# Two row scatters and two powers on GpSimd, in another order, in the experts' loop of a one-core transformer block

## The chip, the cores and the metric

The kernel runs on one core of a Trainium2 chip. A core has TensorE (PE, matmuls), VectorE (DVE), ScalarE (ACT), GpSimd (POOL) and SyncE (SP), each with an instruction stream of its own; they meet only through semaphores. The metric is the device time of one execution in microseconds (us), the median of several runs.

## The reference, cut to what matters

Input is (8, 256, 128), which is 2048 tokens of 128 channels in fp32. Twelve layers of attention without a softmax, a layer norm, one attention block with a softmax and a gate, and then a mixture of eight experts, which is where the change lies:

```python
x = _ln(src + attn, n1_g, n1_b); xr = x.reshape(-1, d)
top_v, top_i = jax.lax.top_k(xr @ moe_gate_w + moe_gate_b, 2)
wts = jax.nn.softmax(top_v, axis=-1)
chosen = jnp.max(top_i, axis=-1)                       # one expert a token
def expert(W1, B1, G, Bt, W2, B2, rsc):
    hh = xr @ W1 + B1                                  # 128 -> 256
    hh = jax.nn.gelu(_ln(hh, G, Bt), approximate=False)
    return (hh @ W2 + B2) * rsc + xr                   # 256 -> 128
sel = outs of the chosen expert
moe = sel * jnp.sum(wts, axis=-1, keepdims=True)
y = _ln(x + moe, n2_g, n2_b)                           # end of the block
out = _layernorm(src + y)                              # last norm of the program
```

Each token thus needs three norms after its expert's first product: of the 256 hidden values, of the sum of its row and the expert's output, and of the last residual sum. Each of them needs one reciprocal square root of a variance.

## The kernel before, in words

Until about 350 us of the profiled execution the kernel computes the twelve layers, the attention block and the routing. Then GpSimd scatters the 2048 token rows into a DRAM buffer `sorted_rows`, so that each tile of 128 rows has one expert. Tiles are padded, which gives 22 of them, and the experts' loop takes two at a time: `NPAIR = 11` pairs, m = 0 to 10. Padding rows carry a row number beyond the output, and the last scatter drops them.

The loop is written out by hand on each engine, and no scheduler changes the order; what sets it is the order of the code and the waits in it. For pair m:

- SP loads the pair's rows into XS (L511). PE turns them (L1040), ACT copies the turned rows (L1101, `copy_x`), PE multiplies by W1 (L1051, L1052).
- DVE takes mean and sum of squares of the hidden values into MVX (L1382, called from `hidden_statistics`), and turns the latter into a variance in VEX (L1645). POOL raises VEX to the power -0.5 (L643), which gives RSX. DVE makes the shift NBX from it (L1664), ACT normalises (L1264), PE turns the result (L1063), ACT applies the gelu (L1275), PE multiplies by W2 (L1074, L1076).
- DVE adds the row and the weighted output into FT (L1653), takes statistics (L1382 into MV3) and the variance VE3 (L1658; the profile prints VE). POOL raises VE3 to -0.5 (L647), which gives RS3 (printed as RS). DVE subtracts the mean (L1676) and then scales by RS3 and adds the residual (L1682). This is `block_sum`.
- DVE takes statistics of that sum (L1382 into the upper half of MVX) and the variance (L1669 into the upper half of VEX). POOL raises it to -0.5 in the same instruction as the hidden variance of a later pair (L643). DVE makes NBX (L1664), ACT normalises in place in FT (L1284, `output_rows`), and POOL scatters the two tiles of 128 rows to the output by two indirect DMAs (L652, `scatter_rows`).

One iteration i of each engine therefore works on several pairs. On DVE iteration i is: statistics of the hidden values of pair i+1, variance of the block sum of pair i-2, hidden variance of pair i+1, weighted sum of pair i-1, NBX(i), block sum of pair i-1. On POOL iteration i is: RSX(i), the power over both of those variances; RS(i-1), the power of the weighted sum; and the two scatters of pair i-3. RSX(i) needs the two variances that DVE wrote behind the block sum of pair i-2; the block sum of pair i-1 needs RS(i-1). FT has four buffers, so that DVE's weighted sum of pair m waits until pair m-4 has been stored.

What DVE does in one iteration, and what it waits for, stands in this order in the program of before (its rows are the same in the changed program; `sum_rstd` is the semaphore of RS, `hidden_and_block_rstd` that of RSX):

```order
L1664 SCALAR_TENSOR_TENSOR NBX<-MVX,RSX 128x4 [waits hidden_and_block_rstd]
L1676 SCALAR_TENSOR_TENSOR STK<-STK,MV,ROWS 128x128 [waits sum_mean_variance]
L1676 SCALAR_TENSOR_TENSOR STK<-STK,MV,ROWS 128x128
L1682 SCALAR_TENSOR_TENSOR STK<-STK,RS,ARENA 128x128 [waits block_sum_steps,sum_rstd]
L1682 SCALAR_TENSOR_TENSOR STK<-STK,RS,ARENA 128x128
L1382 BN_STATS MVX<-STK 128x6 [waits block_sum_steps]
L1382 BN_STATS MVX<-PS 128x6 [waits hidden_done]
L1669 TENSOR_SCALAR VEX<-MVX 128x2 [waits block_mean_variance]
L1645 TENSOR_SCALAR VEX<-MVX 128x2 [waits hidden_statistics]
```

The two waits on POOL's results stand on the first and the fourth row; the two rows at the end write what POOL's next RSX reads.

Of the kernel before, what the change touches and what calls it, by code (L numbers as in the profile page):

```python
# [8 lines left out]
u32 = mybir.dt.uint32  # L9
# [4 lines left out]
P = 128  # L14
B, T, C = 8, 256, 128
TT = T // P
NT = B * TT
# [16 lines left out]
NPAIR = NS // 2  # L34
NFT, NLD = 4, 2
RW = 2 * C + 4
CEPS, CSW, CROW = 2 * C, 2 * C + 1, 2 * C + 2
# [23 lines left out]
def build(nc, x_d, lw_d, lb_d, fw, consts, out_d):  # L61
    ctx = ExitStack()
    with ctx:
# [3 lines left out]
        def sem(name):  # L67
            return ctx.enter_context(nc.semaphore(name))
# [73 lines left out]
        def late_piece(n):  # L142
            la[0] += n
            return late[:, la[0] - n:la[0]]

        X2T = arena[:, 2 * NT * P:3 * NT * P]
        XS = arena[:, 0:2 * NPAIR * RW].rearrange("p (m k c) -> p m k c", m=NPAIR, k=2)
        FT = late_piece(NFT * 2 * C).rearrange("p (u k c) -> p u k c", u=NFT, k=2)
# [64 lines left out]
        out_rows = out_d.rearrange("b t c -> (b t) c")  # L213
# [138 lines left out]
        s_os = [sem(f"output_rows_stored_{u}") for u in range(NFT)]  # L352
# [163 lines left out]
        def _(pool):  # L516
# [50 lines left out]
            for i in range(4):  # L567
                k, c = flat(KF)[:, cols(i)], cols(i)
# [67 lines left out]
            def hidden_and_block_rstd(i):  # L636
                u = i % 2
                k = slice(0 if i + 1 < NPAIR else 2, 4 if i >= 2 else 2)
                if i + 1 < NPAIR:
                    pool.wait_ge(s_vex, i + 2)  # L640
                if i >= 2:
                    pool.wait_ge(s_vel, i - 1)
                nc.gpsimd.tensor_tensor(RSX[:, u, k], VEX[:, u, k], NH[:, k], ALU.pow).then_inc(s_rsx, 1)  # L643

            def sum_rstd(m):
                pool.wait_ge(s_ve3, m + 1)
                nc.gpsimd.tensor_tensor(RS3[:, m % 2], VE3[:, m % 2], NH[:, 0:2], ALU.pow).then_inc(s_rs3, 1)  # L647

            def scatter_rows(m):
                pool.wait_ge(s_f4, m + 1)  # L650
                for k in range(2):
                    nc.gpsimd.indirect_dma_start(out_rows, bass.IndirectOffsetOnAxis(XS[:, m, k, CROW:CROW + 1].bitcast(u32), 0), FT[:, m % NFT, k, :],  # L652
                                                 None, bounds_check=NT * P - 1, oob_is_err=False).then_inc(s_os[m % NFT], 16)

            for i in range(-1, NPAIR + 2):
                hidden_and_block_rstd(i)
                if 0 <= i - 1 < NPAIR:
                    sum_rstd(i - 1)
                if 0 <= i - 3 < NPAIR:
                    scatter_rows(i - 3)  # L660
            scatter_rows(NPAIR - 1)

        @block.tensor
        def _(pe):
# [1092 lines left out]
```

## Time and profile before

| | |
|---|---|
| time, median of 3 runs | 439.36 us (438.03 to 440.47) |
| the profiled execution's own time | 439.09 us |
| its span, first to last instruction | 436.6 us |
| mean granted TensorE clock | 0.955 |
| busy over the span: PE, DVE, ACT, POOL | 87%, 61%, 47%, 29% |
| experts' loop, first RSX of POOL to the end | about 375 to 436.6 us |

In the page's row of POOL, a slice of the span is about 10.9 us; the last four slices read 8, 8, 8 and 5 tenths, and the share over the whole span says nothing of them. In the rows below each row of the timeline has the start in us from the span's start, the busy time in us, the engine, the line, the operation, what it writes and reads, and in brackets how long the engine was idle just before and what ended that.

### The profile page before, as it was taken

To read this page: it belongs to the slowest core of one execution; us is meant where nothing else is said; L and a number is where in the kernel's file an instruction comes from. 1 tells how busy PE (TensorE), PEld (TensorE's weight loads), DVE (VectorE), ACT (ScalarE), POOL (GpSimd) and SP (SyncE) were. 2 spreads that over 40 slices of the span, in tenths; PEclk is the share of its full clock that TensorE was granted. 3 is DMA by queue.
4 is the path that set the end of the run, shared out by engine and by line. 5 is a ranking of instruction groups with operands and counts; after the bars stand their busy time and mean duration, and the time that the engine had idled before them with its cause. 6 is when DMAs were issued, how large, how long until landed. Compare 5 with 4: busy or idle time off the path is not lost.

```text
span 436.6 us, 9460 instructions
## 1 busy us (share of the span) xinstructions
PE 379.6 (87%) x3327; PEld 271.3 (62%) x3327; DVE 267.0 (61%) x594; ACT 206.7 (47%) x426; POOL 126.1 (29%) x168
## 2 busy tenths in 40 slices
PE   5999999999999999787989999999998817787740
PEld 5799999999999999635334444444446503575530
DVE  0544344443444435747889999999748980388870
ACT  2233433324333243277118777877675110488850
POOL 8840000000000000336211111111415076158885
PEclk9899999999999999998999999999999966999965
DMA  5342244432344371017951333333000025610000
GB/s 159 90 177 110 86 163 177 177 121 74 160 177 177 128 240 68 2 43 183 363 193 23 78 78 80 77 75 75 22 10 0 2 98 152 182 35 38 31 25 5
DMA packets 36281, 45.36 MB, mean 104 GB/s; under 512 B 6225, under 2 KB 29361, under 8 KB 35996
## 3 DMA queue, kind: packets, MB, share of 16 engines
q1 hardware_dynamic: 34780, 41.80, 30.0%
q0 software_dynamic: 1472, 3.18, 2.0%
q8 instruction: 17, 0.28, 0.3%
q14 instruction: 12, 0.10, 0.1%
HBM read 18.52 MB, written 26.84 MB: 104 GB/s over the span
## 4 chain that ended last, share of the span: by engine, by line
PE 69%; DVE 11%; POOL 7%; issue 6%; ACT 4%; DMA 1%; POOLq 0%; ACTq 0%; SPq 0%; DVEq 0%
PE PS L873 8%; PE PS L952 6%; PE PS L724 6%; PE PS L743 5%; PE PS L748 5%; PE PS L710 5%; PE PS L761 5%; PE PS L767 5%; PE PS L885 4%; PE PS L857 4%; POOL out L652 4%; DVE NM L1443 2%; PE PS L880 2%; POOL RSX L643 2%; PE PS L734 2%
## 5 line engine op out<-in xcount | busy, mean ns | idle before, releaser
L1101 ACT ACTIVATE ARENA<-PS 128x512 f32<-128x512 f32 (+2 forms) x99 | 58.7, 595 | 107.3 <-PE PS L724 42.5
L1222 ACT ACTIVATE PT<-PS 128x512 f32<-128x512 f32 x128 | 69.8, 601 | 39.9 <-PE PS L952 39.5
L1443 DVE TENSOR_REDUCE NM<-PS 128x4 f32<-128x1024 f32 x66 | 78.1, 1211 | 4.3 <-PE PS L857 3.7
L555 POOL TENSOR_SCALAR VE<-MV 128x4 f32<-128x4 f32 x4 | 0.8, 196 | 154.3 <-DVE MV L1382 154.2
L885 PE MATMUL PS<-XT,IDN 128*128 128x512 f32 (+1 forms) x72 | 34.2, 606 | 10.0 <-issue 10.0
L873 PE MATMUL PS<-PT,VS 128*32 128x256 f32 x512 | 40.9, 391 | 0.2 <-ACT PT L1222 0.2
L1345 DVE TENSOR_TENSOR ARENA<-PS,IDN 128x512 f32<-128x512 f32 x24 | 16.6, 692 | 38.2 <-PE PS L748 38.2
L952 PE MATMUL PS<-STK 51*128 51x256 bf16 x256 | 36.0, 272 | 1.5 <-ACT PT L1222 0.5
L1354 DVE COPY ARENA<-PS 128x512 f32<-128x512 f32 x22 | 15.2, 692 | 26.8 <-PE PS L767 26.8
L1340 DVE TENSOR_TENSOR ARENA<-PS,MASK 128x512 f32<-128x512 f32 x24 | 15.6, 687 | 23.9 <-PE PS L735 23.8
L885 PEld LDWEIGHTS PS<-XT,IDN 128*128 128x128 f32 x72 | 13.3, 201 | 23.0 <-issue 22.4
L584 POOL CAST SH<-SHF 16x128 bf16<-16x128 f32 x16 | 4.5, 281 | 78.9 <-DVE SHF L1454 78.9
L857 PE MATMUL PS<-STK 48*128 48x256 bf16 x264 | 25.9, 274 | 0.0
L724 PE MATMUL PS<-ARENA 128*128 128x128 f32 x192 | 25.8, 290 | 0.0
L952 PEld LDWEIGHTS PS<-STK 51*128 51x128 bf16 x256 | 15.7, 94 | 14.4 <-ACT PT L1222 8.9
L748 PE MATMUL PS<-ARENA 128*128 128x128 f32 x192 | 24.4, 280 | 0.0
L743 PE MATMUL PS<-ARENA 128*128 128x136 f32 x192 | 24.3, 279 | 0.1
L710 PE MATMUL PS<-ARENA 128*128 128x128 f32 x176 | 24.4, 281 | 0.0
L724 PEld LDWEIGHTS PS<-ARENA 128*128 128x128 f32 x192 | 23.8, 202 | 0.0
L652 POOL DMA_INDIRECT out<-STK,ARENA x22 | 22.1, 1005 | 5.5 <-issue 5.5
L743 PEld LDWEIGHTS PS<-ARENA 128*128 128x128 f32 x192 | 23.1, 190 | 0.3 <-DVE ARENA L1340 0.3
L748 PEld LDWEIGHTS PS<-ARENA 128*128 128x128 f32 x192 | 22.7, 191 | 0.0
(228 smaller groups left out, 735.3 us busy)
## 6 DMA issues: line engine op xcount, KB each, us to landing
sorted_rows<-PT SPq DMA_DIRECT2D x20, 780.0 KB, 4.5
ARENA<-in_lw SPq DMA_DIRECT2D x12, 321.0 KB
STK<-key_rows SPq DMA_DIRECT2D x18, 192.0 KB, 3.2
STK<-query_rows SPq DMA_DIRECT2D x18, 192.0 KB, 3.7
ARENA<-sorted_rows SPq DMA_DIRECT2D x22, 130.0 KB, 2.1
key_rows<-ARENA SPq DMA_DIRECT2D x6, 384.0 KB, 5.9
query_rows<-ARENA SPq DMA_DIRECT2D x6, 384.0 KB, 5.6
W<-in_w SPq DMA_DIRECT2D x2, 1024.0 KB, 6.3
```

The costliest lines, as they stand in the source:

```text
L652: nc.gpsimd.indirect_dma_start(out_rows, bass.IndirectOffsetOnAxis(XS[:, m, k, CROW:CROW + 1].bitcast(u32), 0), FT[:, m % NFT, k, :], None ...
L710: last = mm(bank(g, 3)[:, (n % GB) * C:(n % GB + 1) * C], IA[:, 1 - u, n, :], RT[:, n, :], start=True, stop=True)
L724: last = mm(bank(g, 0)[:, b * C:(b + 1) * C], G[:, GB * g + b, :], W[:, CVT:CVT + C], start=True, stop=True)
L743: last = mm(bank(g, b // 2)[:, o:o + BQ], MF[:, GB * g + b, :], W[:, CQN:CQN + BQ], start=True, stop=True)
L748: last = mm(bank(g, 2)[:, b * C:(b + 1) * C], BT[:, GB * g + b, 0:C], W[:, CPT:CPT + C], start=True, stop=True)
L857: last = mm(PS[:, 2 * (j % 2) + g, hh * T:(hh + 1) * T], QS[rows(g, KMAX), slot, h, (j % 2) * P:(j % 2 + 1) * P], KS[rows(g, KMAX), slot, ...
L873: last = mm(PS[QW * k:QW * (k + 1), 6, 0:T], VS[:, slot, j % 2, 4 * (j // 2) + k, :], PT[:, (2 * j + k // 2) % 4, k % 2, :], start=j % 2 = ...
L885: mm(PS[:, k, 0:width], IDN[:], XTF[:, 0:width], start=True, stop=True)
L952: o = mm(PS[:, 4 + k, hh * T:(hh + 1) * T], KS[rows(k, KEXP), r, h, (j % 2) * P:(j % 2 + 1) * P], QS[rows(k, KEXP), r, h, :], start=True, ...
L1101: copy = lambda out, in_: nc.scalar.activation(out, in_, ACT.Copy)
L1222: nc.scalar.activation(PT[:, (2 * j + k) % 4], PS[:, 4 + k, :].rearrange("p (h t) -> p h t", h=2), ACT.Exp).then_inc(s_exp, 1)
L1443: nc.vector.tensor_reduce(NM[:, slot, j // 4, :, h:h + 2, j % 2], PS[:, 2 * (j % 2):2 * (j % 2) + 2, :].rearrange("p g (h t) -> p g h t", ...
```

## The change

The function `scatter_rows(m)`, which issued both scatters of a pair behind both powers, gets a second argument k and issues one. In the loop the first scatter of pair i-3 is now issued between RSX(i) and RS(i-1), and the second behind RS(i-1). The last pair's two scatters behind the loop stay together. All waits stay as they are; the wait on `s_f4` is now written ahead of each of the two scatters.

```diff
-            def scatter_rows(m):
+            def scatter_rows(m, k):
                 pool.wait_ge(s_f4, m + 1)
-                for k in range(2):
-                    nc.gpsimd.indirect_dma_start(out_rows, bass.IndirectOffsetOnAxis(XS[:, m, k, CROW:CROW + 1].bitcast(u32), 0), FT[:, m % NFT, k, :],
-                                                 None, bounds_check=NT * P - 1, oob_is_err=False).then_inc(s_os[m % NFT], 16)
+                nc.gpsimd.indirect_dma_start(out_rows, bass.IndirectOffsetOnAxis(XS[:, m, k, CROW:CROW + 1].bitcast(u32), 0), FT[:, m % NFT, k, :],
+                                             None, bounds_check=NT * P - 1, oob_is_err=False).then_inc(s_os[m % NFT], 16)
 
             for i in range(-1, NPAIR + 2):
                 hidden_and_block_rstd(i)
+                if 0 <= i - 3 < NPAIR:
+                    scatter_rows(i - 3, 0)
                 if 0 <= i - 1 < NPAIR:
                     sum_rstd(i - 1)
                 if 0 <= i - 3 < NPAIR:
-                    scatter_rows(i - 3)
-            scatter_rows(NPAIR - 1)
+                    scatter_rows(i - 3, 1)
+            for k in range(2):
+                scatter_rows(NPAIR - 1, k)
```

On POOL, where the loop reaches its first scatters (iterations 1 to 4), the rows before are these; `RSX` is the power over both variances, `RS` the power of the weighted sum, `out` the output in DRAM:

```order
L647 TENSOR_TENSOR RS<-VE,NH 128x2
L643 TENSOR_TENSOR RSX<-VEX,NH 128x4
L647 TENSOR_TENSOR RS<-VE,NH 128x2
L643 TENSOR_TENSOR RSX<-VEX,NH 128x4
L647 TENSOR_TENSOR RS<-VE,NH 128x2
L652 DMA out<-STK,ARENA 2048x128 x2
L643 TENSOR_TENSOR RSX<-VEX,NH 128x4
L647 TENSOR_TENSOR RS<-VE,NH 128x2
L652 DMA out<-STK,ARENA 2048x128 x2
```

and in the changed program, where the scatter's line is L651:

```order
L647 TENSOR_TENSOR RS<-VE,NH 128x2
L643 TENSOR_TENSOR RSX<-VEX,NH 128x4
L651 DMA out<-STK,ARENA 2048x128
L647 TENSOR_TENSOR RS<-VE,NH 128x2
L651 DMA out<-STK,ARENA 2048x128
L643 TENSOR_TENSOR RSX<-VEX,NH 128x4
L651 DMA out<-STK,ARENA 2048x128
L647 TENSOR_TENSOR RS<-VE,NH 128x2
L651 DMA out<-STK,ARENA 2048x128
```

One of the two scatters has moved ahead of RS in each of the nine iterations that have both (i = 3 to 11).

At the end of POOL's stream (iterations 10 to 12 and the last pair) the difference is this, with the rows of before marked - and those of the changed program marked +:

```order
 L643 TENSOR_TENSOR RSX<-VEX,NH 128x2
+L651 DMA out<-STK,ARENA 2048x128
 L647 TENSOR_TENSOR RS<-VE,NH 128x2
-L652 DMA out<-STK,ARENA 2048x128 x2
+L651 DMA out<-STK,ARENA 2048x128
 L643 TENSOR_TENSOR RSX<-VEX,NH 128x2
-L652 DMA out<-STK,ARENA 2048x128 x4
+L651 DMA out<-STK,ARENA 2048x128 x4
```

Iteration 12 has no RS, so that its two scatters and the last pair's two follow one another as before. The order on PE, DVE, ACT and SP is the same in both programs, line numbers apart.

## Rows read from the trace of the kernel before

**Rows 1.** Chain that ended last, from 380 us on: shares by line.
```profile
by line: POOL out L652 28.8%; issue 28.6%; POOL RSX L643 12.6%; POOL RS L647 7.7%; DVE MVX L1382 3.6%; POOLq L63 2.7%; DVE STK L1682 2.2%; DVE STK L1653 2.2%; PE PS L1076 1.9%; DVE MV L1382 1.6%; DVE VE L1658 0.6%; PE PS L1074 0.5%; DVE VEX
```

**Rows 2.** Timeline of POOL, iterations 2 to 6, then starts of 9 to 12.
```profile
385.57 1.01 POOL L643 TENSOR_TENSOR RSX<-VEX,NH 128x4 f32<-128x4 f32 x1 [2.00 <-DVE VEX L1645]
386.75 0.84 POOL L647 TENSOR_TENSOR RS<-VE,NH 128x2 f32<-128x2 f32 x1 [0.18 <-DVE VE L1658]
389.58 1.01 POOL L643 TENSOR_TENSOR RSX<-VEX,NH 128x4 f32<-128x4 f32 x1 [1.99 <-DVE VEX L1645]
390.76 0.84 POOL L647 TENSOR_TENSOR RS<-VE,NH 128x2 f32<-128x2 f32 x1 [0.18 <-DVE VE L1658]
391.79 1.11 POOL L652 DMA_INDIRECT out<-STK,ARENA  x1 [0.18 <-issue]
393.20 0.98 POOL L652 DMA_INDIRECT out<-STK,ARENA  x1 [0.30 <-issue]
394.18 1.07 POOL L643 TENSOR_TENSOR RSX<-VEX,NH 128x4 f32<-128x4 f32 x1
...
398.43 1.05 POOL L643 TENSOR_TENSOR RSX<-VEX,NH 128x4 f32<-128x4 f32 x1
399.46 0.69 POOL L647 TENSOR_TENSOR RS<-VE,NH 128x2 f32<-128x2 f32 x1
400.33 1.03 POOL L652 DMA_INDIRECT out<-STK,ARENA  x1 [0.19 <-issue]
401.67 0.97 POOL L652 DMA_INDIRECT out<-STK,ARENA  x1 [0.30 <-issue]
402.65 1.06 POOL L643 TENSOR_TENSOR RSX<-VEX,NH 128x4 f32<-128x4 f32 x1
...
415.35 1.06 POOL L643 TENSOR_TENSOR RSX<-VEX,NH 128x4 f32<-128x4 f32 x1
...
419.57 0.76 POOL L643 TENSOR_TENSOR RSX<-VEX,NH 128x2 f32<-128x2 f32 x1
...
423.51 0.74 POOL L643 TENSOR_TENSOR RSX<-VEX,NH 128x2 f32<-128x2 f32 x1
...
427.42 0.74 POOL L643 TENSOR_TENSOR RSX<-VEX,NH 128x2 f32<-128x2 f32 x1
```

**Rows 3.** Timeline of DVE, iteration 2, behind the power of the weighted sum.
```profile
387.62 0.61 DVE L1682 SCALAR_TENSOR_TENSOR STK<-STK,RS,ARENA 128x128 f32<-128x128 f32 x2 [0.33 <-POOL RS L647]
...
389.33 0.17 DVE L1645 TENSOR_SCALAR VEX<-MVX 128x2 f32<-128x2 f32 x1
```

**Rows 4.** Timeline of DVE and ACT, iteration 5, which has scatters.
```profile
399.52 0.16 DVE L1664 SCALAR_TENSOR_TENSOR NBX<-MVX,RSX 128x4 f32<-128x4 f32 x1 [0.35 <-POOL RSX L643]
399.60 0.61 DVE L1676 SCALAR_TENSOR_TENSOR STK<-STK,MV,ROWS 128x128 f32<-128x128 f32 x2
...
400.31 0.62 DVE L1682 SCALAR_TENSOR_TENSOR STK<-STK,RS,ARENA 128x128 f32<-128x128 f32 x2
...
400.63 0.87 ACT L1284 ACTIVATE STK<-STK,NBX,RSX 128x128 f32<-128x128 f32 x2
...
402.02 0.17 DVE L1645 TENSOR_SCALAR VEX<-MVX 128x2 f32<-128x2 f32 x1
```

**Rows 5.** Timeline of DVE, iteration 10 to 11, without hidden statistics.
```profile
421.16 0.61 DVE L1682 SCALAR_TENSOR_TENSOR STK<-STK,RS,ARENA 128x128 f32<-128x128 f32 x2
...
422.27 0.17 DVE L1669 TENSOR_SCALAR VEX<-MVX 128x2 f32<-128x2 f32 x1
```

**Rows 6.** Windows of iterations 5, 9 and 10: busy time by engine, granted clock.
```profile
398.43:402.65 4.22, 3.30 (x23) 2.56 (x22) 3.66 (x14) 3.55 (x10) 3.72 (x5) 1.00 0.09 35
...
415.35:419.57 4.22, 2.10 (x14) 1.57 (x14) 3.56 (x14) 3.18 (x9) 3.73 (x4) 0.83 0.05 18
419.57:423.51 3.94, 2.37 (x10) 2.02 (x10) 2.84 (x11) 1.45 (x4) 3.44 (x5) 0.50 0.08 33
```

**Rows 7.** Timeline of PE, second product at either clock.
```profile
403.47 0.68 PE L1076 MATMUL PS<-W,STK 128*128 x4
...
420.39 1.19 PE L1076 MATMUL PS<-W,STK 128*128 x4
```

## The prediction, made before the changed kernel ran

> **What bounds the kernel now.** I read the chain that ended last, cut to the stretch from 380 us on, because the change touches nothing earlier. POOL's lines lead it: the scatters with 28.8%, the two powers with 12.6% and 7.7%, and most of the "issue" share lies between them [rows 1]. Next POOL's timeline. From iteration 4 on a power over both variances (RSX) starts on the very end of the scatter before it: 401.67 + 0.97 = 402.64, and RSX starts at 402.65 [rows 2]. DVE's timeline says whether the data were there earlier: the variance that RSX(6) reads was written at 402.02 + 0.17 = 402.19 [rows 4]. An idle POOL takes 0.08 us to react (389.33 + 0.17 = 389.50, start at 389.58 [rows 2, 3]), so RSX(6) could have begun at 402.27 and began 0.38 us later. POOL is therefore the bound of the loop before, but with only 0.38 us to spare: just under it lies a ring through POOL and DVE.
>
> POOL's own cycle in iteration 5, start to start [rows 2]: RSX to RS 399.46 - 398.43 = 1.03, RS to the first scatter 0.87, scatter to scatter 1.34, second scatter to the next RSX 0.98; sum 4.22.
>
> The ring: RSX(i), RS(i-1), DVE's scaling L1682, statistics, variances, RSX(i+1). Iterations 2 and 3 show it bare, since iteration 2 has no scatters: 389.58 - 385.57 = 4.01 us, with POOL idle 1.99 us before RSX(3) [rows 2]. Its parts: 1.01 for RSX, 0.17 until RS starts, 0.84 for RS, 0.03 until L1682 starts at 387.62, 1.88 from there to the end of L1645 at 389.50, and 0.08 to RSX [rows 2, 3]. The sum is 4.01.
>
> So the loop has two limits: 4.22 by POOL's sum and 4.01 by the ring. The 1.88 holds in an iteration with scatters too (400.31 to 402.19 [rows 4]).
>
> **The change part by part.** Nothing is added or removed. Nine scatters, the first of each pair in iterations 3 to 11, move ahead of RS(i-1). Their indirect DMAs start earlier by an RS at most; who waits for them is DVE's weighted sum four pairs later, far off. The moved scatter needs ACT's rows of pair i-3, which are made in the iteration before (in iteration 5 they end at 400.63 + 0.87 = 401.50 [rows 4], and the scatter that needs them would come at about 402.65 + 1.06 + 0.19 = 403.9), so it adds no wait of its own. What queues behind it on POOL is RS, and DVE waits for RS at L1682.
>
> *POOL's sum.* RSX 1.06, 0.19 to a scatter, scatter 1.03, RS 0.74 at most (a power of two columns right behind a scatter takes 0.74 to 0.76 [rows 2]), 0.18, scatter 1.03: 4.23. The gap of 0.30 between the two scatters goes, and two gaps of 0.18 stand where one stood. No gain in the sum.
>
> *The ring.* A scatter is now in it. A scatter holds the power behind it until its own end, as the seam at 402.64/402.65 shows. The moved scatter begins while DVE's L1676 is running, since L1676 starts 0.12 after RSX's end (398.43 + 1.05 = 399.48, 399.60) and the scatter 0.18 after it. The one scatter that began with a DVE operation of that kind 0.15 us old took 1.11 (391.79); the others took 1.03 and 0.97 [rows 2]. I take 1.07. For RS I take 0.72, between 0.69 and 0.74. The ring then is 1.01 + 0.18 + 1.07 + 0.72 + 0.03 + 1.88 + 0.08 = 4.97 us. It now exceeds POOL's sum, so POOL falls idle by 4.97 - 4.23, about 0.7 us, before each RSX, and each iteration costs 4.97 instead of 4.22 or 4.23. The same from the other side: RS ends 1.01 + 0.18 + 1.07 + 0.72 = 2.98 after RSX's start, where it ended at 399.46 + 0.69 - 398.43 = 1.72 before; L1682 had started 1.88 after it because L1676 stood ahead of it, and now starts at 3.01. That is 1.13 late; 0.38 of it are eaten by the room found above; 0.75 are left.
>
> Sum over the loop, by the starts of RSX [rows 2]:
> - 3 to 4: before 394.18 - 389.58 = 4.60. Now, with the first scatter's 1.11 kept, 5.01: +0.41.
> - 4 to 9, five iterations: before 415.35 - 394.18 = 21.17. Now 5 x 4.97 = 24.85: +3.68.
> - 9 to 10: no hidden statistics, so from L1682 to the end of the variance it is 422.27 + 0.17 - 421.16 = 1.28 instead of 1.88 [rows 5]. Ring 4.97 - 0.60 = 4.37; before 4.22: +0.15.
> - 10 to 11 and 11 to 12: RSX has two columns, some 0.72 instead of 1.01. Ring 4.08, above POOL's 0.74 + 0.19 + 1.03 + 0.74 + 0.18 + 1.03 = 3.91. Before 3.94 and 3.91: +0.14 and +0.17.
> - From RSX(12) on nothing moved: the four scatters of the last two pairs follow as before. +0.
>
> Together +4.55 us. On the profiled execution's own 439.09 (2.5 more than its span, all outside the loop) this is 443.6; its time stands 0.3 below the median of 439.36, so for a median I say 443.9.
>
> *Ends of the unknown costs.* No row shows a scatter ahead of RS. Low: scatter 0.97, RS 0.69, which is 0.13 less in each of nine iterations, -1.2 in all. High: scatter 1.11, RS 0.84 as when its data came late [rows 2], and DVE 0.1 slower to react: +0.26 times nine, +2.3. The runs before spread by 1.3 to either side.
>
> **The rivals.**
> *A, the scatter does not hold RS.* This would be the other side: if a power could run beside a scatter's issue, RS would end as before and POOL's sum would shrink to the bare ring's 4.01. Five iterations give 5 x (4.01 - 4.23) = -1.1, the step 3 to 4 gives 4.01 - 4.60 = -0.6: 437.7, not slower. It decides when the hold is under about 0.3 us, since L1682 may be only 0.38 late before RSX is. For it: only that the profile calls the gaps "issue". Against: each of the six four-column RSX behind scatters starts on the scatter's end, with its data ready before.
> *B, the two limits swap without effect.* If RS is not what DVE waits for, the cycle stays POOL's 4.23 and the time 439.4. For it: in iteration 5 L1682 shows no wait on RS [rows 4]. Against: RS ended at 400.15 and L1682 began at 400.31, behind L1676; there is 0.16 us to spare, and the move is over 1.
> *C, DVE's operations on two SBUF tiles hold the scatter.* L1676 reads FT and ROWS while the moved scatter runs. If the whole rest of its 0.61 us, some 0.54, came on top of the 1.03, the ring would be 4.93 + 0.54 = 5.47: nine iterations at +0.5 more, 448.4. For it: 1.11 against 1.03, and RS 0.84 with L1676 already running against 0.69 without [rows 2]. Against: those surcharges are 0.08 and 0.15, not 0.5.
> The Trainium skill, SBUF — State Buffer, on the port pair that VectorE and GpSimd share, says that a VectorE instruction with two SBUF inputs and a GpSimd instruction that reads SBUF take turns, and that the later one fully blocks until the first has finished. By that rule C would hold; the trace agrees with the direction and with at most 0.15 us of it.
> *D, TensorE's clock falls in the loop.* PE is busy 3.30 of 4.22 us at full clock in iteration 5; with 2.10 of 4.22 in iteration 9 the clock fell, to 0.83 over the stretch, and 0.50 behind it, the lower of its two levels [rows 6]. At 4.97 a cycle PE is busy two thirds. At the lower level the second product's four matmuls take 1.19 instead of 0.68 [rows 7]; 3.2 us of PE would be about 5.5, over the ring, and +0.5 in some five iterations: 446.5. Against: PE would then be fully busy, and it works one to two iterations ahead of DVE, so a single fall is hidden.
>
> **How the numbers follow.** Forecast 80%; A 4%, B 4%, C 5%, D 7%. The forecast's own range is 443.9 - 1.2 - 1.0 to 443.9 + 2.3 + 0.8, that is 441.7 to 447.0; it takes in D, and leaves out A, B and C. About 0.5%, 2.2 us, is what a measurement of this kernel can tell from no change. Slower by more than that is the forecast less its lowest edge, with C and D: 0.90. Within 0.5%: B, most of A and the forecast's edge: 0.07. Faster: the rest of A, 0.03.
>
> **What would show it.** In POOL's timeline an idle of about 0.7 us ahead of each four-column RSX from iteration 4 on, ended by DVE's variance; RSX starts 4.9 to 5.0 us apart; RS starting on the end of a scatter; in DVE's timeline a wait of about 1.2 us ahead of the scaling that was L1682, ended by POOL's RS; the last stretch from RSX(12) to the end as long as before. RSX starts 4.2 apart would make the ring wrong and B or A right; a moved scatter of 1.4 us or more would be C; a clock of 0.5 before iteration 9 with DVE waiting on PE would be D.

## The result, and the profile after

The changed kernel takes 446.0 us in the median of 4 runs (444.64 to 447.57) against 439.92 of before: ratio 1.0144, with a 95% interval of 1.0107 to 1.0181. On another chip, with 5 runs of the changed kernel and 19 of before, it was 444.1 against 439.22: 1.0112 (1.0076 to 1.0147). Both intervals lie above 1: it is slower by 5 to 6 us.

The loop accounts for this. From RSX(3) to RSX(12) POOL took 427.42 - 389.58 = 37.84 us before [rows 2] and takes 435.44 - 392.18 = 43.26 now: +5.42, which is a ratio of 1.0123 and lies in both intervals. In the second pair of runs it was 43.22. Behind RSX(12) nothing changed: 9.16 us to the end of the span, 9.18 before.

POOL's timeline of the changed kernel, RSX(3), iterations 4 and 6, and RSX(12), with the columns of [rows 2]:

```profile
392.18 1.01 POOL L643 TENSOR_TENSOR RSX<-VEX,NH 128x4 f32<-128x4 f32 x1 [2.00 <-DVE VEX L1647]
...
397.18 1.04 POOL L643 TENSOR_TENSOR RSX<-VEX,NH 128x4 f32<-128x4 f32 x1 [0.71 <-DVE VEX L1647]
398.43 1.03 POOL L651 DMA_INDIRECT out<-STK,ARENA  x1 [0.20 <-issue]
399.49 0.74 POOL L647 TENSOR_TENSOR RS<-VE,NH 128x2 f32<-128x2 f32 x1
400.42 1.11 POOL L651 DMA_INDIRECT out<-STK,ARENA  x1 [0.19 <-issue]
402.24 1.04 POOL L643 TENSOR_TENSOR RSX<-VEX,NH 128x4 f32<-128x4 f32 x1 [0.71 <-DVE VEX L1647]
...
407.29 1.04 POOL L643 TENSOR_TENSOR RSX<-VEX,NH 128x4 f32<-128x4 f32 x1 [0.72 <-DVE VEX L1647]
408.53 1.17 POOL L651 DMA_INDIRECT out<-STK,ARENA  x1 [0.20 <-issue]
409.73 0.74 POOL L647 TENSOR_TENSOR RS<-VE,NH 128x2 f32<-128x2 f32 x1
...
412.48 1.04 POOL L643 TENSOR_TENSOR RSX<-VEX,NH 128x4 f32<-128x4 f32 x1 [0.71 <-DVE VEX L1647]
...
435.44 0.72 POOL L643 TENSOR_TENSOR RSX<-VEX,NH 128x2 f32<-128x2 f32 x1
```

Where RSX of before stood on the end of a scatter, with no bracket behind it [rows 2], it now has one: POOL was idle for 0.71 us and DVE's variance released it. RS starts on the end of the moved scatter (398.43 + 1.03 = 399.46, 399.49). The starts of RSX are 5.06 and 5.19 us apart.

DVE's timeline at the same places answers [rows 4]:

```profile
398.34 0.67 DVE L1678 SCALAR_TENSOR_TENSOR STK<-STK,MV,ROWS 128x128 f32<-128x128 f32 x2
400.26 0.61 DVE L1684 SCALAR_TENSOR_TENSOR STK<-STK,RS,ARENA 128x128 f32<-128x128 f32 x2 [1.25 <-POOL RS L647]
...
401.98 0.17 DVE L1647 TENSOR_SCALAR VEX<-MVX 128x2 f32<-128x2 f32 x1
...
408.44 0.61 DVE L1678 SCALAR_TENSOR_TENSOR STK<-STK,MV,ROWS 128x128 f32<-128x128 f32 x2
410.51 0.61 DVE L1684 SCALAR_TENSOR_TENSOR STK<-STK,RS,ARENA 128x128 f32<-128x128 f32 x2 [1.45 <-POOL RS L647]
```

L1684 is the scaling that was L1682. It waited for nothing in iteration 5 of before, and waits 1.25 us for POOL's RS now; 1.89 us later (400.26 to 402.15) the variance is written, and 0.09 after that RSX starts. These two waits close the ring. In the sums of waits over the loop of the changed kernel (us in total, times, longest) they are:

```profile
DVE STK L1684 <- POOL RS L647: 11.3, 9, 1.5
...
POOL RSX L643 <- DVE VEX L1647: 6.3, 7, 2.0
```

The chain that ended last, from 383 us on, says the same by shares. The answer to [rows 1]:

```profile
by line: POOL out L651 21.8%; POOL RSX L643 13.6%; POOL RS L647 13.5%; issue 13.4%; DVE MVX L1384 13.3%; DVE STK L1684 8.1%; DMA ARENA<-sorted_rows 3.5%; POOLq L63 2.5%; DVE STK L1655 2.0%; DVE MV L1384 1.4%; DVE VEX L1671 1.0%; POOLq L651 
```

DVE's scaling and statistics (8.1% and 13.3%) were 2.2% and 3.6% before: the chain has left POOL alone and goes round POOL and DVE. TensorE's clock stood at its upper level (1.00) in each window up to the end of iteration 8, and fell in iteration 9, as it had before. The windows of iterations 5 and 9 (columns as in [rows 6]):

```profile
402.24:407.29 5.05, 3.31 (x23) 2.55 (x24) 3.69 (x14) 3.57 (x9) 3.92 (x4) 1.00 0.08 29
...
422.72:427.17 4.45, 2.24 (x13) 1.63 (x13) 3.06 (x12) 2.59 (x7) 3.92 (x4) 0.63 0.04 15
```

The profiled execution of the changed kernel was also 2.6 us late at RSX(3), where no changed instruction has run yet. Half of that, 1.3 us, is a wait of POOL for DVE's routing (idle 11.27 us where it was 10.00); 1.6 had come before it (POOL's last power ahead of that wait starts at 338.75 instead of 337.13), and 0.3 was won back behind it. The windows of that stretch in the kernel before and in the changed one:

```profile
338.00:350.00 12.00, 10.47 (x68) 6.23 (x66) 10.90 (x45) 1.47 (x4) 1.70 (x3) 1.00 0.01 2
```

```profile
340.00:352.00 12.00, 11.61 (x64) 7.00 (x63) 9.80 (x42) 1.47 (x4) 0.73 (x2) 0.78 0.01 2
```

The clock was 0.78 there instead of 1.00. In five of the experiments below that have a scatter ahead of RS, RSX(3) started at 389.4 to 390.3, and in two at 391.6 and 391.9, so it goes with the execution, and not with the order.

### The profile page after: what moved, and what is told of

Read it like the earlier page. It is cut to its first block, busy times and chain, and to the rows that moved or that the text cites. A ratio compares the mean times of both kernels' runs of the same rounds, so it can differ in the third digit from the quotient of the medians.

```text
span 444.6 us, 9460 instructions
## 1 busy us (share of the span) xinstructions
PE 383.1 (86%) x3327; PEld 272.4 (61%) x3327; DVE 267.6 (60%) x594; ACT 207.0 (47%) x426; POOL 127.6 (29%) x168
## 4 chain that ended last, share of the span: by engine, by line
PE 63%; POOL 11%; DVE 10%; ACT 5%; DMA 5%; issue 4%; SPq 1%; POOLq 0%; DVEq 0%; ACTq 0%
PE PS L875 8%; PE PS L954 6%; PE PS L726 5%; PE PS L745 5%; PE PS L750 5%; PE PS L712 5%; PE PS L763 5%; PE PS L769 5%; PE PS L859 4%; POOL sorted_rows L634 3%; POOL out L651 3%; ACT ARENA L1103 2%; POOL RSX L643 2%; POOL RS L647 2%; DVE MVX L1384 2%
## 5 line engine op out<-in xcount | busy, mean ns | idle before, releaser
L887 PE MATMUL PS<-XT,IDN 128*128 128x512 f32 (+1 forms) x72 | 35.9, 632 | 10.0 <-issue 10.0
L875 PE MATMUL PS<-PT,VS 128*32 128x256 f32 x512 | 41.8, 398 | 0.3 <-ACT PT L1224 0.2
L651 POOL DMA_INDIRECT out<-STK,ARENA x22 | 23.5, 1069 | 4.6 <-issue 4.6
```

The costliest lines, as they stand in the source:

```text
L875: last = mm(PS[QW * k:QW * (k + 1), 6, 0:T], VS[:, slot, j % 2, 4 * (j // 2) + k, :], PT[:, (2 * j + k // 2) % 4, k % 2, :], start=j % 2 = ...
L887: mm(PS[:, k, 0:width], IDN[:], XTF[:, 0:width], start=True, stop=True)
```

## Experiments

Two theories stood against each other. **Ring**: RS is late behind the scatter, DVE's scaling is late behind RS, and the next RSX is late behind DVE. **POOL's work**: alternating scatters and powers, or the port beside DVE, made POOL's own work longer. In what follows "the loop" is the time from RSX(3) to RSX(12): 37.84 us before, 43.26 changed; "cycle" is from one RSX to the next.

**The changed kernel again (e0_changed_again).** No edit.

> The changed kernel again, beside the kernel before on one chip, for a closer interval. The loop from RSX(3) to RSX(12) took 37.84 us before and 43.26 us changed, +5.4. If nothing outside the loop differs (ring theory), the medians differ by 5.4 within about 0.5: ratio 1.012 to 1.013. If something outside the loop is slower too (the stretch before RSX(3) was 2.6 us longer in the changed profile), the ratio is 1.015 or more again and the stretch ahead of RSX(3) is longer again.

Measured: ratio 1.0112 (1.0076 to 1.0147), loop 43.22. The medians differ by 4.9, at the edge of the stated half microsecond around 5.4; the ratio is just under the expected 1.012 to 1.013, which its interval takes in. In this profile too RSX(3) was late (391.87), so the part ahead of the loop is not settled by this run alone; the kernels below settle it.

**DVE does not wait for RS, changed order (e1_changed_free).**

```diff
-                dve.wait_ge(s_rs3, m + 1)
-                    o = stt(f, f, RS3[:, m % 2, k:k + 1], XS[:, m, k, C:2 * C], ALU.mult, ALU.add)
+                    o = stt(f, f, IDN[:, k:k + 1], XS[:, m, k, C:2 * C], ALU.mult, ALU.add)
```

> The changed order, but DVE's scaling in the block sum reads a constant column instead of RS3 and has no wait on it; POOL does all it did. Leaves out the reciprocal root of the weighted sum. Ring theory (RS behind the scatter makes DVE late, and DVE makes RSX late): the ring is cut, RSX starts follow at POOL's own sum, 1.04 + 0.20 + 1.03 + 0.03 + 0.74 + 0.19 + 1.11 = 4.3 us, RSX(3) to RSX(12) about 38.5, time about 440.5. Rival (POOL itself got slower by mixing scatters and powers, or by the port shared with DVE): RSX starts stay 5.05 apart, time 445 to 446.

Measured: 438.94 us, below the expected 440.5, ratio 1.0018 (0.9987 to 1.0048), loop 38.24, cycles 4.32 and 4.33 but for the first, 4.27, and the last two, 4.01. POOL issues exactly what the changed kernel issues, in its order, and the loss is gone. Its timeline (POOL, then DVE of the same iteration):

```profile
398.31 1.05 POOL L643 TENSOR_TENSOR RSX<-VEX,NH 128x4 f32<-128x4 f32 x1
...
402.64 1.05 POOL L643 TENSOR_TENSOR RSX<-VEX,NH 128x4 f32<-128x4 f32 x1
```

```profile
399.39 0.16 DVE L1666 SCALAR_TENSOR_TENSOR NBX<-MVX,RSX 128x4 f32<-128x4 f32 x1 [0.45 <-POOL RSX L643]
399.47 0.66 DVE L1678 SCALAR_TENSOR_TENSOR STK<-STK,MV,ROWS 128x128 f32<-128x128 f32 x2
400.17 0.61 DVE L1683 SCALAR_TENSOR_TENSOR STK<-STK,IDN,ARENA 128x128 f32<-128x128 f32 x2
```

RSX again has no idle time ahead of it, and the scaling (here L1683) starts 0.04 behind the subtraction. The ring is cut, and POOL's sum is the bound: 4.33, that is 0.1 more than before. This 0.1 is what the mixed order costs POOL itself in a cycle; over the loop it comes to 0.4 only, since the first cycle, 4.27, is 0.33 shorter than the 4.60 of before.

**The same cut in the order of before (e2_before_free).**

> The order of before, with the same cut at DVE's scaling. Ring theory: POOL's sum of 4.22 is the bound there and the ring is not, so nothing moves: RSX 4.22 apart, RSX(3) to RSX(12) 37.8 less at most 0.5, ratio 1.000. Rival (the ring bounds before too): 0.1 to 0.2 a cycle shorter, time 438.5.

Measured: 439.05 us, ratio 0.9998 (0.9973 to 1.0024), loop 37.94. The ring was no bound before. One cycle took 4.36 instead of 4.22: its first scatter took 1.16, with DVE's scaling at 0.61 beside it, where in the other steady cycles the scatter took 1.03 or 1.04 and the scaling 0.68.

**Both scatters between the powers (e3_both_ahead).**

```diff
-                    scatter_rows(i - 3, 0)
+                    for k in range(2):
+                        scatter_rows(i - 3, k)
                 if 0 <= i - 1 < NPAIR:
                     sum_rstd(i - 1)
-                if 0 <= i - 3 < NPAIR:
-                    scatter_rows(i - 3, 1)
```

> Both scatters of a pair between the two powers. Ring theory: the ring is 1.04 + 0.20 + 1.03 + 0.30 + 0.97 + 0.03 + 0.74 + 0.03 + 1.89 + 0.09 = 6.3 us, six cycles of it, then 5.7, 5.4 and 5.4: RSX(3) to RSX(12) about 54.4, time about 456.5, POOL idle 2 us a cycle. Rival (the cost is that of alternating scatters and powers, or of a lost back-to-back pair): fewer alternations than in the changed kernel, as many as before, so no slower than before, about 440.

Measured: 455.01 us, ratio 1.0354 (1.0317 to 1.0390), loop 53.94, six cycles of 6.26 or 6.27, then 5.66, 5.35 and 5.34. The scatters stand back to back again, as before the change, and the kernel is slower by 16 us. POOL's timeline of iteration 4:

```profile
396.46 1.01 POOL L643 TENSOR_TENSOR RSX<-VEX,NH 128x4 f32<-128x4 f32 x1 [1.99 <-DVE VEX L1646]
397.65 1.05 POOL L651 DMA_INDIRECT out<-STK,ARENA  x1 [0.18 <-issue]
399.01 0.97 POOL L651 DMA_INDIRECT out<-STK,ARENA  x1 [0.30 <-issue]
399.98 0.75 POOL L647 TENSOR_TENSOR RS<-VE,NH 128x2 f32<-128x2 f32 x1
402.73 1.01 POOL L643 TENSOR_TENSOR RSX<-VEX,NH 128x4 f32<-128x4 f32 x1 [2.00 <-DVE VEX L1646]
```

POOL is idle for 1.99 or 2.00 us a cycle, as in the bare ring of [rows 2], and both scatters lie in the ring. The loss is three times that of the changed kernel, with fewer alternations of scatter and power.

**The change in iterations 3 to 6 only (e4_ahead_to_6).** The condition on i is added to the moved scatter; from iteration 7 on both follow RS.

> The changed order in iterations 3 to 6 only, the order of before from iteration 7 on. Ring theory, additive by cycle: the first four cycles as in the changed kernel (5.00, 5.06, 5.05, 5.19, sum 20.3), the rest as before (20.5): RSX(3) to RSX(12) 40.8, +3.0, time about 443. Rival (a loss that depends on the clock or on the end of the loop): the loss is not in proportion, 440 or 445.

Measured: 442.76 us, ratio 1.0083 (1.0061 to 1.0105), loop 41.93: +4.1 where +3.0 was expected. The four changed cycles fit (5.00, 5.18, 5.05, 5.04, sum 20.27). Two others were missed. The first cycle of the old order is 4.64, as the step 3 to 4 had been 4.60 [rows 2]: there POOL comes from an idle stretch, waits 0.16 us for RS's input, takes 0.85 for RS and 1.11 for the first scatter behind it, where a steady cycle has 0.69 and 1.03. And the last cycle is 4.62 instead of 3.91. There DVE waited for TensorE, whose clock was 0.50 in the windows from 419 us on:

```profile
427.50 0.61 DVE L1656 SCALAR_TENSOR_TENSOR STK<-PS,ARENA 128x128 f32<-128x128 f32 x2 [0.97 <-PE PS L1079]
```

The proportion of the loss therefore holds by cycle, with these two costs beside it, which neither theory had. That the median came out at the expected 443 all the same is in part luck: the profiled execution took 443.91, the longest of the four, and whether the others had these costs no trace shows.

**One more power on POOL, changed and before (e6_filler_changed, e7_filler_before).** After the scatters of iterations 3 to 11:

```diff
+                    if i <= NPAIR:
+                        nc.gpsimd.tensor_tensor(VE[:, i:i + 1], VE[:, 14:15], NH[:, 0:1], ALU.pow)
```

> The changed kernel with one more power, of one column and about 0.55 us, on POOL behind the second scatter in iterations 3 to 11; its result is used nowhere. Ring theory: POOL is idle 0.71 us there while it waits for DVE, so the cycle stays 5.05 in the first six cycles, and grows by up to 0.5 in the last three, where POOL is idle only 0.1: RSX(3) to RSX(12) +1.3 at most, time 446 to 447. Rival (POOL's own work bounds the changed kernel): +0.55 times nine, +5.

> The kernel before with the same extra power behind both scatters. Here POOL's sum is the bound: +0.55 in each of nine cycles, cycle 4.77, RSX(3) to RSX(12) about 42.8, time about 444.5. Rival (POOL has hidden room before): no more than +1.

Measured: changed 447.06 us, ratio to before 1.0186 (1.0145 to 1.0227), loop 44.08, six cycles of 5.01 or 5.02, then 4.88, 4.56 and 4.56. Before 443.94 us, 1.0128 (1.0096 to 1.0159), loop 42.53, a first cycle of 5.17, then 4.74 to 4.77, and the last two 4.44 and 4.42. POOL's timelines, the changed one first:

```profile
396.64 1.02 POOL L643 TENSOR_TENSOR RSX<-VEX,NH 128x4 f32<-128x4 f32 x1
...
400.95 0.59 POOL L663 TENSOR_TENSOR VE<-VE,NH 128x1 f32<-128x1 f32 x1
401.65 1.02 POOL L643 TENSOR_TENSOR RSX<-VEX,NH 128x4 f32<-128x4 f32 x1
```

```profile
399.00 1.03 POOL L643 TENSOR_TENSOR RSX<-VEX,NH 128x4 f32<-128x4 f32 x1
...
403.21 0.59 POOL L662 TENSOR_TENSOR VE<-VE,NH 128x1 f32<-128x1 f32 x1
```

The same 0.59 us of work costs nothing in a cycle of the changed kernel, where it fills the idle 0.71, and 0.52 in a cycle of before (4.75 against 4.23). Over the loop it is +0.8 against +4.7. The +0.8 is +1.3 in the last three cycles, which had less idle time to fill, and -0.5 in the first six, among which none has a scatter of 1.17. This is the plainest sign of which limit holds in which kernel: POOL's work bounds the kernel before, and does not bound the changed one.

**One scatter of each pair left out, order of before (e9_without_first).** The waits that count finished scatters wait for one a pair instead of two.

> The order of before without the first scatter of each pair, whose 128 rows are not stored: the dose of zero scatters in the ring, and POOL's sum no longer a bound (1.01 + 0.17 + 0.84 + 0.18 + 1.1 = 3.3). Ring theory: the bare ring, 4.01 in each of the first six cycles, then about 3.4, 3.1 and 3.1: RSX(3) to RSX(12) about 33.7, and two scatters less behind RSX(12), 2.6; time about 433. Rival (POOL's own sum is all that counts, in each kernel): cycles of 4.22 - 1.34 = 2.9, RSX(3) to RSX(12) under 30.

Measured: 433.98 us, ratio 0.9859 (0.9795 to 0.9923), loop 35.67; cycles 4.04, 3.87, 4.07, 4.06, 4.06, 4.07, 3.46, 3.42, 4.62. POOL's timeline of iteration 6:

```profile
402.06 1.04 POOL L643 TENSOR_TENSOR RSX<-VEX,NH 128x4 f32<-128x4 f32 x1 [0.72 <-DVE VEX L1645]
403.25 0.86 POOL L647 TENSOR_TENSOR RS<-VE,NH 128x2 f32<-128x2 f32 x1 [0.15 <-DVE VE L1658]
404.29 1.11 POOL L652 DMA_INDIRECT out<-STK,ARENA  x1 [0.18 <-issue]
406.12 1.04 POOL L643 TENSOR_TENSOR RSX<-VEX,NH 128x4 f32<-128x4 f32 x1 [0.71 <-DVE VEX L1645]
```

The bare ring is there, 4.06 or 4.07 where 4.01 was expected, and POOL is idle in it. The three last cycles are 2 us longer in sum than expected, the last one mostly, for the same reason as above: DVE waited 1.15 us for TensorE at the lower clock. The stretch behind RSX(12) is 3.0 us shorter than before (6.15 for 9.18), where 2.6 was expected.

```profile
422.19 0.61 DVE L1653 SCALAR_TENSOR_TENSOR STK<-PS,ARENA 128x128 f32<-128x128 f32 x2 [1.15 <-PE PS L1076]
```

In order of how many scatters lie in the ring, the steady cycle is 4.07 (none), 5.05 (one), 6.27 (two).

**What collides with the moved scatter (e5_one_input, e8_no_subtract).** In the changed kernel the moved scatter takes 1.03 us with L1678 at 0.67 beside it, or 1.17 with L1678 at 0.61, and which of the two changes from cycle to cycle and from profile to profile. Two edits of L1678:

```diff
-                    o = stt(f, f, MV3[:, m % 2, k, MEA:MEA + 1], ROWS[:, 2, :], ALU.subtract, ALU.mult)
+                    o = nc.vector.tensor_scalar(f[:, 0:C - 1], f[:, 0:C - 1], MV3[:, m % 2, k, MEA:MEA + 1], None, ALU.subtract)
```

```diff
-                for k in range(2):
-                    f = FT[:, m % NFT, k, :]
-                    o = stt(f, f, MV3[:, m % 2, k, MEA:MEA + 1], ROWS[:, 2, :], ALU.subtract, ALU.mult)
-                o.then_inc(s_f2, 1)
+                nc.vector.tensor_scalar(MVX[:, u, 2:4, MEA], MV3[:, m % 2, :, MEA], 1.0, None, ALU.mult).then_inc(s_f2, 1)
```

> The changed order, with DVE's mean subtraction (L1678) over 127 of 128 columns and with one tile as input instead of two; leaves out the product with the norm's weights and the last column there. Port theory (the scatter's 1.03 or 1.17 and L1678's 0.67 or 0.61 are one collision of 0.06 to 0.14 us, taken by either): the moved scatter takes 1.03 or less in every cycle, no 1.17, and the cycle is 4.95 to 5.03 all through; RSX(3) to RSX(12) 42.6 to 43.0. Rival (the 1.17 comes from elsewhere): cycles of 5.19 remain.

> The changed order, with DVE's mean subtraction (L1678, 0.61 to 0.67 us beside the moved scatter) left out; a copy of two columns stands in its place. If L1678 is what collides with the moved scatter: the scatter takes 1.03 or less in every cycle, never 1.10 or 1.17, each of the first six cycles 4.95 to 5.05, RSX(3) to RSX(12) 42.5 to 42.9, since the ring itself does not pass through L1678. Rival (the partner is ACT's hidden normalise, which starts at the same moment): cycles of 5.17 to 5.19 remain in some.

Measured with one input: ratio 1.0157 (1.0100 to 1.0215), loop 43.16; the scatter takes 1.03 or 1.10, and the cycles are 5.05 and 5.11 in turn. The 1.17 is gone, but a smaller surcharge is left, so this expectation held only in part (the loop of 43.16 is above the 42.6 to 43.0 stated). The edit changes two things, the second input and one column of 128, and does not tell them apart. Measured without the subtraction: ratio 1.0128 (1.0057 to 1.0198), loop 42.96 (just above the 42.9 stated), the moved scatter 1.03 or 1.04 in every cycle, the cycles 5.00 and then 5.04 to 5.06:

```profile
394.92 1.04 POOL L643 TENSOR_TENSOR RSX<-VEX,NH 128x4 f32<-128x4 f32 x1 [0.71 <-DVE VEX L1647]
396.16 1.03 POOL L651 DMA_INDIRECT out<-STK,ARENA  x1 [0.20 <-issue]
397.23 0.73 POOL L647 TENSOR_TENSOR RS<-VE,NH 128x2 f32<-128x2 f32 x1
...
399.97 1.04 POOL L643 TENSOR_TENSOR RSX<-VEX,NH 128x4 f32<-128x4 f32 x1 [0.71 <-DVE VEX L1647]
```

ACT's normalise still runs beside the scatter there. That no scatter takes 1.17 would not settle the partner by itself, since the kernel with the extra power has none either, with L1678 in place at 0.65. The pairing does: in each four-column cycle from iteration 4 on of the changed kernel and of its second profile, either L1678 takes 0.67 and the scatter 1.03, or 0.61 and 1.17. The experiment also shows that the loss as such needs no collision: 5.05 remains without it.

It shows one collision more. In iteration 2 of before, which has no scatter, RS started 0.06 behind the subtraction (386.69, 0.61 us of DVE) and took 0.84 [rows 2]. Without the subtraction, after the same idle time, it takes 0.70, and the bare cycle is 3.88 instead of 4.01. First the subtraction of before, then RS without it:

```profile
386.69 0.61 DVE L1676 SCALAR_TENSOR_TENSOR STK<-STK,MV,ROWS 128x128 f32<-128x128 f32 x2
```

```profile
387.23 0.70 POOL L647 TENSOR_TENSOR RS<-VE,NH 128x2 f32<-128x2 f32 x1 [0.18 <-DVE VE L1660]
```

So the bare ring of 4.01 holds some 0.14 of collision between RS and the subtraction. In the changed order RS comes behind the scatter, when the subtraction is over, and takes 0.74.

## Why the prediction was right, and where it missed

- *The bound of before.* POOL's sum of 4.22, with the bare ring of 4.01 just under it. The filler in the order of before (+0.52 a cycle) and the kernel with one scatter less (4.07) show both.
- *The hold.* A scatter holds the power behind it to its own end: RS at 399.49 behind a scatter that ended at 399.46. Rival A, that it does not, is out.
- *The wait of DVE.* About 1.2 us were foreseen, 1.25 came, and 1.45 with a scatter of 1.17. Rival B, that RS would not be what DVE waits for, is out; with the wait cut, the changed order costs nothing that the runs can tell (1.0018).
- *POOL idle.* About 0.7 us were foreseen, 0.71 came. The size is in part luck: the ring is 5.05 for 4.97, and POOL's sum is 4.34 for 4.23, since the second scatter took 1.11 where 1.03 was put and each seam between instructions a little more. The two misses nearly cancel.
- *The tail.* Unchanged, 9.16 against 9.18.
- *Rival C* came true in a small form: the collision exists and costs 0.14 us in some cycles, not 0.5 in each. The 0.84 of RS, which the prediction took once as a collision and once as the price of late data, is a collision: 0.70 without the subtraction. The Trainium skill, SBUF — State Buffer, section "SBUF: two separate sides", says of the port pair that VectorE and GpSimd share that the later of the two fully blocks while the other's instruction has it. The trace agrees that one of the two is held, now DVE by 0.06, now the scatter by 0.14. It does not show a hold of the length of L1678's remaining 0.5, and a tensor_scalar with one tile as input still cost the scatter 0.07 or itself 0.06.
- *Rival D* did not bear on the changed kernel: the clock was 1.00 until iteration 8. It did bear on two of the experiments, in their last cycle.

**The step that missed** is the size of the ring's terms. +4.55 was forecast for the loop, +5.42 came; the direction and the range held. By terms: RSX to the moved scatter takes 1.04 + 0.20 = 1.24, where 1.19 was put; from RS's start to L1684 it is 0.77 for 0.75; from L1684 to RSX 1.98 for 1.96. That makes 5.05 or 5.06 for 4.97 in an undisturbed cycle. In the two cycles with a scatter of 1.17 (it was put at 1.07) it is 5.19 and 5.18. Over the five cycles from 4 to 9 that is 25.54 for 24.85, +0.69; over the last three 12.72 (4.45, 4.13, 4.14) for 12.53, +0.19; and the first was 5.00 for 5.01. The sum of the misses is 0.87. The price for RSX was taken from a POOL that had idled 2 us, 1.01 and 0.18; after an idle of 0.71 it is 1.04 and 0.20, and no row of before had that case. Why it is so was not found out. The forecast median of 443.9 is 2.1 below the first measured one and 0.2 below the second. The loop's miss explains 0.9 of the first; that the second is so near is luck, since its loop of 43.22 misses by as much. What the executions without a profile spent ahead of the loop is not on record.

No version here that does all the work beats the kernel before. The order it has, both scatters behind both powers, is the one with no scatter in the ring; the room between its 4.22 and the ring's 4.07 is 0.15 a cycle, about 1 us over the loop. It would take less work on POOL to reach it; whether an order other than those run here makes POOL's sum smaller than 4.22 was not tried.

## What to carry to other kernels

An engine that is always busy is not free to be reordered: ask for each of its results who waits for it and whether that waiter feeds the engine's next turn. Write down two numbers for a loop, the sum of the bounding engine's work and the length of the longest ring through it, and put work that nobody in the loop waits for behind the results that somebody does; a piece moved into the ring counts in full, less only the room between the two numbers. A small piece of useless work on the engine tells which number holds: it costs nearly its full length where the engine is the bound (0.52 of 0.59 here), and nothing where the ring is, as long as it fits into the idle time.

## What the runs showed of the hardware

- A collision between an indirect DMA's issue on GpSimd and a DVE operation on SBUF tiles is taken by either side: 0.06 us on DVE or 0.14 us on GpSimd, in otherwise equal cycles of one execution.
- A power of two columns on GpSimd that started 0.06 us behind DVE's subtraction took 0.84 us, and 0.70 at the same place without the subtraction.
- A second scatter that began 0.15 us into DVE's L1684 took 1.10 or 1.11 us in every cycle of the changed kernel. It took 1.03 or 1.04 in the kernel where DVE no longer waits for RS and that scaling had ended before.
- At TensorE's lower level (0.50 granted) at the end of the loop DVE waited for the second product, 0.97 us in one experiment and 1.15 in another, where the kernel before had waited 0.25 once and the changed one not at all. Windows of about half a microsecond show where the clock left 1.00: in the kernel before behind 418.0, which is 2.6 us into iteration 9; in the one with the change up to iteration 6 behind 419.0, before its iteration 9 begins at 419.43; in the one with a scatter less behind 415.0, 0.8 us into iteration 9. Both of the long waits thus go with a fall earlier in the work than before. The changed kernel's fall was as early (behind 423.5, 0.8 us into iteration 9), but its cycles behind it are longer, 4.13 and 4.14. Why the fall comes where it does is not shown.
